# Output projection per block inside the next block's attention, softmax reciprocal on ScalarE, in a macaron layer

**Profiler page.** One profiled execution on the slowest core, in us unless ns is written; L12 is line 12 of the kernel. 1 busy time (PEld: TensorE's weight loads), 2 busy tenths in 40 slices (PEclk: granted clock), 3 DMA queues, 4 the chain that ended last, 5 costly groups with the idle time before them and its releaser, 6 DMA issues.

```text
span 4456.1 us, 67372 instructions; the slowest of 8 cores (4428.4 to 4456.1 us)
## 1 busy us (share of the span) xinstructions
PE 3450.1 (77%) x25712; PEld 2279.4 (51%) x25712; DVE 1459.2 (33%) x2873; ACT 916.8 (21%) x1969; POOL 285.7 (6%) x412
## 2 busy tenths in 40 slices
PE   0037899996677899998577789999666698999667
PEld 0025555664555654655455555565455465465456
DVE  3423323234232223343413232333433332334431
ACT  2322211112223111112222221111222221111231
POOL 2311000001111000000201000000111100000010
PEclk6568985656888896656788898566688898665689
DMA  7651111002021210000212010100203010100021
GB/s 231 204 191 39 76 39 40 2 1 76 39 76 43 100 52 39 2 2 1 76 58 98 39 76 39 40 2 1 77 38 118 38 76 39 39 2 2 1 76 57
DMA packets 48749, 250.40 MB, mean 56 GB/s; under 512 B 12593, under 2 KB 28977, under 8 KB 43314
## 3 DMA queue, kind: packets, MB, share of 16 engines
q0 software_dynamic: 14720, 197.14, 11.4%
q1 hardware_dynamic: 33714, 48.96, 3.9%
HBM read 208.33 MB, written 37.75 MB: 55 GB/s over the span
## 4 chain that ended last, share of the span: by engine, by line
PE 67%; DMA 11%; DVE 11%; ACT 5%; issue 4%; POOL 1%; DVEq 0%; ACTq 0%; SPq 0%; POOLq 0%
PE gp L537 20%; PE sb L537 12%; PE sb L682 7%; PE pv L777 6%; PE misc L744 5%; PE sb L679 4%; DMA wsl<-sc_wfv 2%; PE misc L417 2%; PE sb L616 2%; PE gp L616 2%; PE misc L450 2%; DMA y<-X 2%; DVE bfBl L441 2%; ACT bfBh L439 2%; DMA wsl<-sc_wfr 2%
## 5 line engine op out<-in xcount | busy, mean ns | idle before, releaser
L537 PE MATMUL gp<-bfAh,wsl 128*128 128x280 bf16 x2048 | 389.6, 293 | 214.9 <-DMA wsl<-sc_wfr 137.5
L537 PE MATMUL gp<-bfAl,wsl 128*128 128x280 bf16 (+2 forms) x2048 | 533.2, 272 | 0.0
L537 PE MATMUL sb<-bfAh,wsl 128*128 128x280 bf16 x2048 | 386.5, 291 | 92.0 <-DMA wsl<-sc_wfv 55.0
L537 PE MATMUL sb<-bfAl,wsl 128*128 128x280 bf16 x1280 | 369.3, 289 | 0.0
L537 PEld LDWEIGHTS gp<-bfAh,wsl 128*128 128x128 bf16 x2048 | 204.8, 101 | 274.8 <-issue 224.1
L537 PE MATMUL gp<-T,wsl 128*128 128x256 bf16 (+2 forms) x2048 | 292.9, 256 | 17.4 <-DMA wsl<-sc_wq 11.1
L679 PE MATMUL sb<-msb,idt 128*128 128x128 bf16 x832 | 235.3, 283 | 83.3 <-ACT e L693 65.5
L537 PEld LDWEIGHTS sb<-bfAh,wsl 128*128 128x128 bf16 x2048 | 204.1, 101 | 149.7 <-issue 100.4
L698 DVE TENSOR_TENSOR el<-e 128x384 bf16<-128x384 f32 (+1 forms) x160 | 80.8, 505 | 541.5 <-ACT e L693 541.5
L777 PE MATMUL pv<-e,vth 128*64 128x128 bf16 (+2 forms) x832 | 245.4, 295 | 0.0
L777 PE MATMUL pv<-e,vtl 128*64 128x128 bf16 (+2 forms) x832 | 241.9, 291 | 0.0
(11 more groups left out here) (177 smaller groups left out, 6213.9 us busy)
## 6 DMA issues: line engine op xcount, KB each, us to landing
wsl<-sc_wfr POOLq DMA_DIRECT2D x8, 4096.0 KB, 15.8
wsl<-sc_wfk POOLq DMA_DIRECT2D x8, 4096.0 KB, 17.9
wsl<-sc_wfv POOLq DMA_DIRECT2D x8, 4096.0 KB, 12.8
wsl<-sc_wak POOLq DMA_DIRECT2D x4, 4096.0 KB, 13.2
wsl<-sc_wav POOLq DMA_DIRECT2D x4, 4096.0 KB, 13.9
wsl<-sc_wq POOLq DMA_DIRECT2D x4, 4096.0 KB, 13.4
wsl<-sc_wo POOLq DMA_DIRECT2D x4, 4096.0 KB, 14.0
X<-x SPq DMA_DIRECT2D x8, 1120.0 KB, 5.8
```

Of the source, the lines that this page charges most:

```text
L537: ins = t.matmul(out_ap, wap(slot, reg, ci, d0, dn), rhs, start=first, stop=(ci == NCH - 1 and j == 2))
```

**Starting point.**

| | before |
|---|---|
| time, median of 2 | 4460.14 us (4459.54 to 4460.73) |
| the profiled execution | 4457.74 us, span 4456.1 us on its slowest core |
| spans of the 8 cores | 4428.4 to 4456.1 us |
| mean granted TensorE clock | 0.750 on that core |
| PE busy | 3450.1 us (77%), 25712 matmuls |
| DVE busy | 1459.2 us (33%) |
| ACT busy | 916.8 us (21%) |
| POOL busy | 285.7 us (6%) |
| chain that ended last | PE 67%, DMA 11%, DVE 11%, ACT 5% |

**Computes.**

```python
x = x + 0.5 * ffn(layernorm(x), W_r, W_k, W_v, mu_r, mu_k)
x = x + attn(layernorm(x), Wq, bq, Wk, bk, Wv, bv, Wo, bo)
x = x + 0.5 * ffn(layernorm(x), W_r, W_k, W_v, mu_r, mu_k)
# x is (4, 4096, 1024) float32, every W is 1024 x 1024
# ffn: xr, xk = mixes of x and x shifted by one token
#      sigmoid(xr @ W_r) * (square(relu(xk @ W_k)) @ W_v)
# attn: 16 heads of 64; a token sees its chunk of 10 and 25 tokens to the left
#      softmax(q k^T / 8 + mask) v, then @ Wo + bo
```

**Change tried.**

`attn_wo` takes one block at a time. The projection of blocks 0, 1 and 3 is put into the attention of blocks 1, 2 and 4, at the third pair of heads (`preempt`); that of block 2 stands by itself, that of block 4 stays at the end. Block 3's attention moves behind block 2's projection, into the groups that are woven with the layer norm. `aeh` and `ael` have one block instead of two. The reciprocal of the softmax sums on VectorE becomes a logarithm and an exponential of its negative on ScalarE.

```diff
-    aeh = A("aeh", [128, NCH * 256], BF16)
-    ael = A("ael", [128, NCH * 256], BF16)
+    aeh = A("aeh", [128, NCH * 128], BF16)
+    ael = A("ael", [128, NCH * 128], BF16)
...
+        v.memset(none1[:, :], -1.0)
...
             head_stage(pr)
             if pr > 0:
                 tail_a(pr - 1, lbl, sz, ws, pieces)
+            if pr == 2 and preempt is not None:
+                preempt()
             if pr > 1:
-                tail_b(pr - 2, lbl, sz, ws, pieces, bi)
+                tail_b(pr - 2, lbl, sz, ws, pieces)
...
-    def attn_wo(q, bi0, nb2, oslot, osres, passlbl):
+    def attn_wo(q, bi, oslot, osres, passlbl):
...
-                return emit_mm24(t, gp[_g][:, 0:_n], _oslot, _dj * 128, 128,
-                                 lambda ci: aeh[:, ci * 256:ci * 256 + _n],
-                                 lambda ci: ael[:, ci * 256:ci * 256 + _n])
+                return emit_mm24(t, gp[_g][:, 0:_sz], _oslot, _dj * 128, 128,
+                                 lambda ci: aeh[:, ci * 128:ci * 128 + _sz],
+                                 lambda ci: ael[:, ci * 128:ci * 128 + _sz])
...
-        def rsev(v, _sz=sz, _rsb=rsb):
-            v.reciprocal(out=_rsb[:, 0:_sz], in_=misc[0:1, 384:384 + _sz])
-            return v.reciprocal(out=_rsb[:, 128:128 + _sz], in_=misc[32:33, 384:384 + _sz])
-        st("vector", rsev, r=["misc"], w=["rs32_%d" % (pr % 2)], note=lbl + " rs p%d" % pr)
...
+        def rsln(s, _sz=sz, _rsb=rsb):
+            s.activation(out=_rsb[:, 0:_sz], in_=misc[0:1, 384:384 + _sz], func=AF.Ln)
+            return s.activation(out=_rsb[:, 128:128 + _sz], in_=misc[32:33, 384:384 + _sz], func=AF.Ln)
+        st("scalar", rsln, r=["misc", "consts"], w=["rs32_%d" % (pr % 2)], note=lbl + " rsln p%d" % pr)
+        def rsex(s, _sz=sz, _rsb=rsb):
+            s.activation(out=_rsb[:, 0:_sz], in_=_rsb[:, 0:_sz], func=AF.Exp,
+                         bias=0.0, scale=none1[0:1, :])
+            return s.activation(out=_rsb[:, 128:128 + _sz], in_=_rsb[:, 128:128 + _sz], func=AF.Exp,
+                                bias=0.0, scale=none1[0:1, :])
+        st("scalar", rsex, r=["rs32_%d" % (pr % 2), "consts"], w=["rs32_%d" % (pr % 2)],
+           note=lbl + " rsex p%d" % pr)
...
             oslot, osres = load_use("wo")
-            attn_pairs(q, 1, 128, qslot, qsres, at)
-            attn_wo(q, 0, 2, oslot, osres, at)
+            attn_pairs(q, 1, 128, qslot, qsres, at,
+                       preempt=lambda: attn_wo(q, 0, oslot, osres, at))
             attn_Q_pair(qslot, qsres, 2, 2, at)
-            attn_pairs(q, 2, 0, qslot, qsres, at)
-            attn_pairs(q, 3, 128, qslot, qsres, at)
+            attn_pairs(q, 2, 0, qslot, qsres, at,
+                       preempt=lambda: attn_wo(q, 1, oslot, osres, at))
             f2 = lbl + " f2"
...
-            attn_wo(q, 2, 2, oslot, osres, at)
-            bgb = (groups_of(attn_Q_pair, qslot, qsres, 4, 1, at)
-                   + groups_of(attn_pairs, q, 4, 0, qslot, qsres, at)
-                   + groups_of(attn_wo, q, 4, 1, oslot, osres, at))
+            attn_wo(q, 2, oslot, osres, at)
+            bgb = (groups_of(attn_pairs, q, 3, 128, qslot, qsres, at)
+                   + groups_of(attn_Q_pair, qslot, qsres, 4, 1, at)
+                   + groups_of(attn_pairs, q, 4, 0, qslot, qsres, at,
+                               preempt=lambda: attn_wo(q, 3, oslot, osres, at))
+                   + groups_of(attn_wo, q, 4, oslot, osres, at))
             weave(capture(cm_ln3), bgb, lead=12)
```

More of the change, by code:

```diff
@@ L217, in build_nc @@
     nb12 = A("nb12", [128, 1], F32)
+    none1 = A("none1", [1, 1], F32)
     PA = nc.alloc_psum_tensor
@@ L654, in attn_Q_pair, with attn_pairs @@
                r=["gp%d" % g, "battn", "qbh"], w=["qbl"], note=lbl + " ql%d" % dj)
-    def attn_pairs(q, bi, qoff, qslot, qsres, passlbl):
+    def attn_pairs(q, bi, qoff, qslot, qsres, passlbl, preempt=None):
         lbl = "%s.b%d" % (passlbl, bi)
@@ L707, in attn_pairs @@
                 tail_a(pr - 1, lbl, sz, ws, pieces)
+            if pr == 2 and preempt is not None:
+                preempt()
             if pr > 1:
-                tail_b(pr - 2, lbl, sz, ws, pieces, bi)
+                tail_b(pr - 2, lbl, sz, ws, pieces)
         tail_a(NCH - 1, lbl, sz, ws, pieces)
-        tail_b(NCH - 2, lbl, sz, ws, pieces, bi)
-        tail_b(NCH - 1, lbl, sz, ws, pieces, bi)
-    def attn_wo(q, bi0, nb2, oslot, osres, passlbl):
[L715 to L719, removed]
+        tail_b(NCH - 2, lbl, sz, ws, pieces)
@@ L720, in attn_wo @@
+        tail_b(NCH - 1, lbl, sz, ws, pieces)
+    def attn_wo(q, bi, oslot, osres, passlbl):
+        lbl = "%s.b%d" % (passlbl, bi)
+        r0, sz = BLOCKS[bi]
         for dj in range(NCH):
             g = dj % 2
-            def mm(t, _dj=dj, _g=g, _n=n, _oslot=oslot):
-                return emit_mm24(t, gp[_g][:, 0:_n], _oslot, _dj * 128, 128,
-                                 lambda ci: aeh[:, ci * 256:ci * 256 + _n],
-                                 lambda ci: ael[:, ci * 256:ci * 256 + _n])
@@ L726, in attn_wo, with mm @@
[L726 to L730, removed]
+            def mm(t, _dj=dj, _g=g, _sz=sz, _oslot=oslot):
+                return emit_mm24(t, gp[_g][:, 0:_sz], _oslot, _dj * 128, 128,
+                                 lambda ci: aeh[:, ci * 128:ci * 128 + _sz],
+                                 lambda ci: ael[:, ci * 128:ci * 128 + _sz])
@@ L731, in attn_wo @@
+            st("tensor", mm, r=["aeh", "ael"] + osres, w=["gp%d" % g], note=lbl + " Wo%d" % dj)
+            st("vector", lambda v, _dj=dj, _g=g, _r0=r0, _sz=sz:
+               v.scalar_tensor_tensor(out=X[:, _dj * P + _r0:_dj * P + _r0 + _sz],
+                                      in0=gp[_g][:, 0:_sz], scalar=bos[:, _dj:_dj + 1],
+                                      in1=X[:, _dj * P + _r0:_dj * P + _r0 + _sz],
                                       op0=ALU.add, op1=ALU.add),
-               r=["gp%d" % g, "battn"], w=hres("X", r0, r0 + n), note=lbl + " Woev%d" % dj)
+               r=["gp%d" % g, "battn"], w=hres("X", r0, r0 + sz), note=lbl + " Woev%d" % dj)
@@ L751, in tail_a, with tail_b @@
         rsb = rs32x[pr % 2]
-        def rsev(v, _sz=sz, _rsb=rsb):
-            v.reciprocal(out=_rsb[:, 0:_sz], in_=misc[0:1, 384:384 + _sz])
-            return v.reciprocal(out=_rsb[:, 128:128 + _sz], in_=misc[32:33, 384:384 + _sz])
-        st("vector", rsev, r=["misc"], w=["rs32_%d" % (pr % 2)], note=lbl + " rs p%d" % pr)
-    def tail_b(pr, lbl, sz, ws, pieces, bi):
+        def rsln(s, _sz=sz, _rsb=rsb):
[9 more added lines that the diff above has]
+           note=lbl + " rsex p%d" % pr)
+    def tail_b(pr, lbl, sz, ws, pieces):
         pb = pr % 3
@@ L793, in tail_b @@
            r=["pv%d" % bk_i, "rb32"], w=["pvt"], note=lbl + " pvm p%d" % pr)
-        po = pr * 256 + (bi % 2) * 128
-        st("scalar", lambda s, _po=po, _sz=sz: s.copy(out=aeh[:, _po:_po + _sz],
+        st("scalar", lambda s, _pr=pr, _sz=sz: s.copy(out=aeh[:, _pr * 128:_pr * 128 + _sz],
                                                       in_=pvt[:, 0:_sz]),
[L797 to L801, removed]
+           r=["pvt"], w=["aeh"], note=lbl + " ah p%d" % pr)
+        st("vector", lambda v, _pr=pr, _sz=sz:
+           v.tensor_tensor(out=ael[:, _pr * 128:_pr * 128 + _sz], in0=pvt[:, 0:_sz],
+                           in1=aeh[:, _pr * 128:_pr * 128 + _sz], op=ALU.subtract),
+           r=["pvt", "aeh"], w=["ael"], note=lbl + " al p%d" % pr)
     def _par_off(par):
@@ L869, in build_nc @@
                                 attn_pairs(q, bi0 + j, 128 * j, qslot, qsres, at)
-                            attn_wo(q, bi0, nb2, oslot, osres, at)
+                                attn_wo(q, bi0 + j, oslot, osres, at)
             ysth(q, 0)
```

**Estimate beforehand.** TensorE was taken as the bound where the change acts, its speed set by the granted clock; 4 x (2.5 - 3 - 2 - 9), about -46 us, gave 4414, taken as 4420 us, range 4340 to 4520.

**Outcome.** Change in run time: -1.8%.

The profiled executions are 4457.74 us before and 4390.97 us after, 67 us apart, which is 1.5% less; 4420 us was forecast, within 2%. As a ratio of means the changed kernel takes 0.9817 of the time of the kernel before (95% interval 0.9775 to 0.9859), 4394.9 us against 4476.7. That overstates the gain: eight executions of the changed kernel lie at 4390.92 to 4400.94 us, but of the eight of the kernel before three lie at 4489.56 to 4510.40 us and five at 4459.54 to 4463.18. On eight cores some executions show a lower granted clock on one die and take longer; the longest are left out of every ratio here, and of two experiments only the profiled execution is undisturbed, so no ratio is given for them. The text therefore goes by the profiled executions, and ratios of different experiments are not subtracted.

The account below looks back on a forecast made before the run.

Parts of the forecast that it names:

- the forecast's own sum: Over four passes: 4 x (2.5 - 3 - 2 - 9), about -46 us, or 4414 us, taken as 4420.
- the likeliest case, within 2%: Whole kernel: time within 2% of the kernel before, chance 0.62; faster by over 2% 0.22, slower by over 2% 0.16.
- The load hides behind more attention: Behind the norm's long stretches: more attention is left to run beside the load of wfr, about 9 us per pass won.
- The norm's long stretches still stop TensorE: Block 3 under the layer norm: VectorE's long stretches stay whole in its queue, PE still falls to 0.00 to 2.24 of 10 us.
- Splitting the projection: Output projection: 256-column matmuls become 128-column ones, two for one, 57 ns instead of half of 104; 2 to 3 us per pass lost.
- filled drains: Before the projections: drains are filled after the change, 2 us per pass won.
- The clock, rises and tails: Around projections inside attention: three more rises lose 9 us, four more full-clock tails win 12 us per pass; near zero.
- The slower case: 128-column matmuls inside attention don't raise the clock: 140 us more, 4550 us with other gains; slower by over 2% had 0.16.
- The reciprocals: Softmax sums in attention: VectorE idles 4.4 us per pair of about 9.11 us, so moving them to ScalarE brings about nothing.

**Why the prediction was right in direction and too small in size.**

The time fell by 67 us of 4458, 1.5% (ratio of means 0.9817, 0.9775 to 0.9859), where 40 us were forecast, 46 by the forecast's own sum. The measured time lay in the range of 4340 to 4520 us, and the likeliest case, within 2%, is where the profiled executions lie.

The main cause is the part that moves block 3's attention under the layer norm of the second feed-forward part. Alone in the kernel before it gave 4417.88 us, 9.6 of the 16.5 us won per pass. What it brings is in the main that TensorE no longer stands still for wfr, the first weights of the second feed-forward part, whose 4 MB load is issued behind GpSimd's mixes of the layer norm; more attention work is now left to run behind them. Between the last output eviction and the first sigmoid, where that wait lies, a pass became 5.1 us shorter with block 3 moved alone and 5.5 us in the changed kernel. Two runs confirm it. The load issued early, ahead of the mixes, in the kernel before gave 4427.93 us (ratio 0.9925, 0.9896 to 0.9953), 7.5 us per pass, 5.7 of them there. And the change with block 3 left in its place and the load issued early took 4393.43 to 4399.21 us, where the changed kernel took 4390.92 to 4400.94: the same.

- **The load hides behind more attention, forecast 9 us per pass: the mechanism right, the size in part by luck.** Block 3 moved alone gave 9.6 us. But that holds all of this part, the split of the projections of blocks 2 and 3 too, and 4.5 us of it lie ahead of the wait for wfr; the load measured by itself is 5.1 to 5.7 us where TensorE waited for it, and at most 7.5. The wait was 6.3 us in the second pass before and 3.8 us in the mean of all passes and cores; it is 0.0 after.
- **The norm's long stretches still stop TensorE: right.** In the second pass the two longest waits there were 18.8 and 8.4 us before, 27.2 together, and are 14.6 and 12.4 us after, 27.0 together. TensorE's idle time per pass fell as far with the early load alone (61.7 to 55.6 us) as with block 3 moved alone (55.6 us).
- **Splitting the projection costs 2 to 3 us per pass: wrong, and the step that failed most.** The forecast set 57 ns for 128 columns against half of 104 ns for 256. The 104 ns come from a count of 48 matmuls in 5 us, which includes those in flight at the window's edges, so the two weren't read the same way; and for the 384 matmuls of a pass these numbers give 384 x (2 x 57 - 104), 3.8 us, and not 2 to 3. Read as rows of 24 matmuls from eviction to eviction it is 1.34 us against half of 2.62 us, 1 us per pass. And the split frees block 0's projection from waiting for block 1's last piece, 1.6 us, and likewise block 2's from block 3's. Made alone, with nothing moved, it shortened the two stretches with the projections by 2.9 us per pass. The forecast had 2 us won for filled drains, but set them down to the new place; its split and drains together cost 0.5 us.
- **The clock, rises and tails, forecast 3 us won net: fair as a sum, its terms too large.** The forecast had 6 us from a projection's start to the rise and 7 us of full clock behind its end. For the projections of blocks 0 and 1 inside attention the changed kernel's traces show 2.2 to 5.5 us and 3.9 to 5.7 us; in the kernel before, the tail that was read as 7 us is 4.8 us from the last matmul of the query projection (826.5 to 831.3 us). Placing those two projections inside attention, alone in the kernel before, shortened the stretches by 3.6 us per pass, 1.6 of which the split alone gave; 2 us are left for place and clock, for half of the projections. The slower case, in which 128 columns don't raise the clock, didn't come.
- **The reciprocals, "about nothing": mis-sized.** With the reciprocals put back on VectorE the changed kernel took 4401.54 us profiled instead of 4390.97, and 2.3 us per pass more. In the blocks where a pair takes 9.1 us nothing changed, as said; but the term was read there and carried to the whole. By stretches it counts in block 0, which runs beside the V projections (1.0 us), in block 1 with what follows it (0.6) and in block 4 (1.6). In block 4 of the second pass TensorE's wait for one of VectorE's short copies was 2.0 us with the reciprocals ahead of it and 1.2 without.

With the split counted as free and the reciprocals at their measured size the forecast's sum of 11.5 us per pass (before it was rounded down) becomes 11.5 + 2.5 + 2.3 = 16.3 us. That it comes so near 16.5 is partly luck, since the 9 us for the load stand for more than the load. The three parts run alone give 9.6 + 3.3 + 2.3 = 15.2 of 16.5 us; what the remaining 1.3 us are, no run tells.

**What to carry to other kernels.**

Before rebuilding a schedule to fill idle time, look at what the queue of a load's issuing engine holds: here a large load stood behind 16 elementwise operations of GpSimd that it has nothing to do with, and an edit that moves its issue brought nearly half of the gain. The same look pays again: in the changed kernel TensorE still waits 9.7 to 10.9 us for wfr in the first feed-forward part of each pass but the first (core 7). A wait that is read in one pass can be the largest of all; 6.3 us in the second pass was 3.8 us in the mean. A term read in a steady stretch (an engine idle 4.4 us in a pair) holds for that stretch; the ends of blocks and the mixed stretches need their own rows. To price a narrower matmul, read evictions from row to row on both sides, and ask what the finer piece no longer has to wait for.

**What the runs showed of the hardware that was not expected.**

- Halving the columns from 256 to 128, with a weight load for each matmul, costs next to nothing at full clock: 55.8 ns (1.34 us / 24) against 109 ns (2.62 us / 24).
- Time at full clock is no measure of what is won. With the projections of blocks 0 and 1 inside attention alone, 5.5 us per pass more at 1.00 and 1.5 us less idle stand against 3.3 us won. With the load of wfr issued early alone, 3.1 us per pass less at 1.00 (120.6 to 117.5) stand beside 7.5 us won.
